# A two-layer graph network: a third attention buffer, another order of the attention tiles, and an earlier split of the next input

## The diff under test

Att tiles pass through three buffers instead of two. In the second half of the attention tiles, att, att_hi, xw_lo and xw_hi are issued in another order, as are z_hi, vb and att_hi before them. x of the next pair is split at the end of a step (x_hi on ScalarE behind the last v_hi and ahead of ab_out, x_lo on GpSimd behind the last h_lo) and no longer at the head of the next step. Step 0 is changed in the same way.

```diff
-        att = sb("att", [2, N])
+        att = sb("att", [3, N])
...
 # ScalarE
                 def xw_and_att_hi():
-                    for g in range(5, 8):
-                        if new:
-                            xw_hi_tile(p, 2 * g - 10)
-                            xw_hi_tile(p, 2 * g - 9)
-                        att_hi_tile(q, g)
-                        if g == 5:
-                            vb_tile(q, 7)
+                    att_hi_tile(q, 5)
+                    vb_tile(q, 7)
                     if new:
-                        xw_hi_tile(p, 6)
-                        xw_hi_tile(p, 7)
+                        xw_hi_tile(p, 0)
+                    att_hi_tile(q, 6)
+                    if new:
+                        xw_hi_tile(p, 1)
+                        xw_hi_tile(p, 2)
+                    att_hi_tile(q, 7)
+                    if new:
+                        for k in range(3, 8):
+                            xw_hi_tile(p, k)
...
                 elif l0:
-                    z_hi_tile(0)
-                    if new:
-                        x_hi_tile(0)
-                    z_hi_tile(1)
-                    if new:
-                        x_hi_tile(1)
-                    z_hi_tile(2)
+                    for g in range(3):
+                        z_hi_tile(g)
                     vb_tile(q, 0)
                     vb_tile(q, 1)
                     z_hi_tile(3)
-                    for g in range(5):
-                        att_hi_tile(q, g)
-                        if g != 2:
-                            z_hi_tile(g + 4 if g < 2 else g + 3)
-                        vb_tile(q, g + 2)
+                    att_hi_tile(q, 0)
+                    z_hi_tile(4)
+                    vb_tile(q, 2)
+                    att_hi_tile(q, 1)
+                    z_hi_tile(5)
+                    vb_tile(q, 3)
+                    att_hi_tile(q, 2)
+                    vb_tile(q, 4)
+                    z_hi_tile(6)
+                    att_hi_tile(q, 3)
+                    vb_tile(q, 5)
+                    att_hi_tile(q, 4)
+                    z_hi_tile(7)
+                    vb_tile(q, 6)
                     xw_and_att_hi()
...
                 v_hi_tile(3)
+                if r + 1 in range(PAIRS):
+                    x_hi_tile(r + 1, 0)
+                    x_hi_tile(r + 1, 1)
                 if new:
                     ab_out_rows()
...
 # VectorE
-                wait(dve, s["att_lo_done"], 8 * q + g - 1)
+                wait(dve, s["att_lo_done"], 8 * q + g - 2 if g > 2 else 8 * q)
...
                 def xw_and_att():
-                    for g in range(5, 8):
-                        if new:
-                            xw_lo_tile(p, 2 * g - 10)
-                            xw_lo_tile(p, 2 * g - 9)
-                        att_tile(q, g)
+                    att_tile(q, 6)
                     if new:
-                        xw_lo_tile(p, 6)
-                        xw_lo_tile(p, 7)
+                        xw_lo_tile(p, 0)
+                        xw_lo_tile(p, 1)
+                    att_tile(q, 7)
+                    if new:
+                        for k in range(2, 8):
+                            xw_lo_tile(p, k)
...
                     att_tile(q, 0)
+                    att_tile(q, 1)
                     z_lo_tile(3)
-                    for g in range(1, 5):
-                        att_tile(q, g)
-                        z_lo_tile(g + 3)
+                    z_lo_tile(4)
+                    att_tile(q, 2)
+                    z_lo_tile(5)
+                    att_tile(q, 3)
+                    att_tile(q, 4)
+                    z_lo_tile(6)
+                    att_tile(q, 5)
+                    z_lo_tile(7)
                     xw_and_att()
...
 # GpSimd: split_x(pair) is the x_lo subtraction of both samples, taken out of the head of the step
+                if at(p, 0):
+                    split_x(r)
...
                             h_lo_tile(q, k)
+                if p >= 0 and r + 1 in range(PAIRS):
+                    split_x(r + 1)
```

More of the change, by code:

```diff
@@ L706, in att_hi_tile @@
                 act.wait_ge(s["att_done"], 8 * q + g + 1)
-                act.activation(att_hi[:, g // NC, g % NC, :], att[:, g % 2, :], ACT.Copy)\
+                act.activation(att_hi[:, g // NC, g % NC, :], att[:, g % 3, :], ACT.Copy)\
                    .then_inc(s["att_hi_done"], 1)
@@ L824, in k_scale, with x_hi_tile @@
                                        scale=s_l[:, k:k + 1]).then_inc(s["kl_done"], 1)
-                def x_hi_tile(j):
+                def x_hi_tile(pair, j):
                     if j == 0:
-                        act.wait_ge(x_landed(r), x_count(r))
-                        act.wait_ge(s["wx_mm"], 8 * r)
-                    act.activation(x_hi[:, j], x_of(r)[:, j], ACT.Copy).then_inc(s["x_hi_done"], 1)
+                        act.wait_ge(x_landed(pair), x_count(pair))
+                        act.wait_ge(s["wx_mm"], 8 * pair)
+                    act.activation(x_hi[:, j], x_of(pair)[:, j], ACT.Copy).then_inc(s["x_hi_done"], 1)
                 def h_hi_tile(k):
@@ L895, in step @@
                     vb_tile(1, 1)
-                    x_hi_tile(0)
+                    x_hi_tile(r, 0)
                     for g in range(5):
                         att_hi_tile(1, g)
+                        z_hi_tile(g + 3)
                         vb_tile(1, g + 2)
-                        z_hi_tile(g + 3)
                         if g == 1:
-                            x_hi_tile(1)
+                            x_hi_tile(r, 1)
                     xw_and_att_hi()
@@ L1240, in att_tile @@
                     dve.wait_ge(s["den_sum_done"], 8 * (q - 1))
-                wait(dve, s["att_lo_done"], 8 * q + g - 1)
-                dve.scalar_tensor_tensor(out=att[:, g % 2, :], in0=a_row[:, j, :], scalar=u_col[:, j, n:n + 1],
+                wait(dve, s["att_lo_done"], 8 * q + g - 2 if g > 2 else 8 * q)
+                dve.scalar_tensor_tensor(out=att[:, g % 3, :], in0=a_row[:, j, :], scalar=u_col[:, j, n:n + 1],
                                          in1=vb_of(q, g), op0=ALU.mult, op1=ALU.max)\
@@ L1494, in step @@
                             constants()
+                    att_tile(1, 5)
                     z_lo_tile(7)
@@ L1640, in step, with split_x @@
                 q, r = p + 1, p + 2
-                if new and p >= 0:
-                    wait(pool, s["wx_mm"], 8 * r)
+                def split_x(pair):
+                    pool.wait_ge(s["wx_mm"], 8 * pair)
                     for j in range(2):
-                        pool.wait_ge(s["x_hi_done"], 2 * r + j + 1)
-                        pool.tensor_tensor(x_lo[:, j], x_of(r)[:, j], x_hi[:, j], ALU.subtract)\
+                        pool.wait_ge(s["x_hi_done"], 2 * pair + j + 1)
+                        pool.tensor_tensor(x_lo[:, j], x_of(pair)[:, j], x_hi[:, j], ALU.subtract)\
                             .then_inc(s["x_lo_done"], 1)
+                if at(p, 0):
+                    split_x(r)
                 if p >= 1:
@@ L1658, in step @@
                         n = (g // NC, g % NC)
-                        pool.tensor_tensor(att_lo[:, n[0], n[1], :], att[:, g % 2, :], att_hi[:, n[0], n[1], :],
+                        pool.tensor_tensor(att_lo[:, n[0], n[1], :], att[:, g % 3, :], att_hi[:, n[0], n[1], :],
                                            ALU.subtract).then_inc(s["att_lo_done"], 1)
```

## The computation

```python
# layer 0: attention over channels' graph
scores = q[:, None, :] + k[:, :, None]            # q = wq.x, k = wk.x
scores = where(scores > 0, scores, 0.01 * scores)
att = softmax(scores, -1)                         # 512 x 512 per sample
agg = einsum('bcn,bmn->bcm', x, att)
x = layernorm(x + relu(einsum('oc,bcm->bom', adj, agg) + bm))
# layer 1: h = x
A_l = relu(cosine(h W_lang)) * not_eye            # 256 x 256
A_g = exp(-dist2(h W_grav) / (2 sigma^2)) * not_eye
K = w * rows(A_l * adj) + (1 - w) * rows(A_g * adj)
x = layernorm(x + (K @ (h W_V)) @ W_O.T)
```

## Where the time went without the edit

| | before |
|---|---|
| median of 3 runs | 1074.2 us (1070.7 to 1075.14) |
| profiled execution: its time / its span | 1072.15 us / 1070.4 us |
| TensorE (PE) busy | 988.4 us, 92% |
| VectorE (DVE) busy | 777.0 us, 73% |
| ScalarE (ACT) busy | 634.4 us, 59% |
| GpSimd (POOL) busy | 396.2 us, 37% |
| mean granted TensorE clock | 0.994 of full speed |
| chain of work that ended last | PE 56%, ACT 14%, DVE 10%, issue 6%, DMA 5%, POOL 2% |

### Profiler output for the unedited kernel

The page is one execution under the profiler, slowest core; times in us unless marked ns, Lnnn a source line. Parts: engine busy times, 40 slices in busy tenths (PEclk is TensorE's granted clock), DMA queues, the critical chain, the costliest instruction groups (busy, mean ns, idle before and its releaser), DMA issues.

```text
span 1070.4 us, 17375 instructions
## 1 busy us (share of the span) xinstructions
PE 988.4 (92%) x5953; PEld 593.4 (55%) x5953; DVE 777.0 (73%) x2370; ACT 634.4 (59%) x1228; POOL 396.2 (37%) x373
## 2 busy tenths in 40 slices
PE   8897998989899898999989899898989989898997
PEld 5655746456464654646465464645646464563664
DVE  5885685958678596777859677685967769596656
ACT  2775566565666656656665665656566665656423
POOL 0424343333444334344433434333353434334301
PEclk9998999999999999999999999999999999999999
DMA  7010221404123140422414032141312314132111
GB/s 256 1 40 21 60 61 60 119 5 134 42 73 105 60 118 2 121 58 61 118 60 108 11 109 69 61 118 39 100 40 100 79 60 118 29 72 79 28 40 52
DMA packets 87655, 77.31 MB, mean 72 GB/s; under 512 B 64704, under 2 KB 65552, under 8 KB 85776
## 3 DMA queue, kind: packets, MB, share of 16 engines
q1 hardware_dynamic: 86896, 76.04, 24.7%
q10 hardware_dynamic: 672, 0.17, 0.1%
HBM read 43.52 MB, written 16.95 MB: 56 GB/s over the span
## 4 chain that ended last, share of the span: by engine, by line
PE 56%; ACT 14%; DVE 10%; issue 6%; DMA 5%; POOL 2%; ACTq 1%; DVEq 0%; POOLq 0%
PE bank L306 17%; PE bank L308 17%; PE bank L307 17%; ACT att_hi L707 4%; DMA ab_row<-ab_line 4%; ACT bank L696 3%; DVE att L1242 3%; DVE xw_lo L1167 3%; PE bank L538 2%; ACT z_hi L788 2%; POOL att_lo L1659 2%; ACT xw_hi L742 2%; DMA ab_line<-ab_out 1%; PE bank L573 1%; DVE qk L1166 1%
## 5 line engine op out<-in xcount | busy, mean ns | idle before, releaser
L1659 POOL TENSOR_TENSOR att_lo<-att,att_hi 128x512 f16<-128x512 f32 x128 | 148.9, 1164 | 164.0 <-ACT att_hi L707 162.8
L306 PE MATMUL bank<-ht_hi,z_hi 128*128 128x256 f16 x512 | 139.8, 273 | 5.0 <-ACT y L736 5.0
L307 PE MATMUL bank<-ht_lo,z_hi 128*128 128x256 f16 x512 | 139.7, 273 | 0.0
L308 PE MATMUL bank<-ht_hi,z_lo 128*128 128x256 f16 x512 | 139.7, 273 | 0.0
L1358 DVE TENSOR_TENSOR z_lo<-bank,z_hi 128x512 f16<-128x512 f32 x128 | 87.6, 685 | 60.6 <-ACT z_hi L788 60.6
L707 ACT ACTIVATE att_hi<-att 128x512 f16<-128x512 f32 x128 | 80.2, 627 | 81.5 <-DVE att L1242 80.7
L1629 POOL TENSOR_TENSOR att_lo<-h,att_hi 128x512 f16<-128x512 f32 x60 | 74.1, 1257 | 116.3 <-ACT att_hi L834 71.2
L1645 POOL TENSOR_TENSOR x_lo<-x_in,x_hi 128x1024 f16<-128x1024 f32 x28 | 59.1, 2131 | 144.4 <-ACT x_hi L830 144.4
L788 ACT ACTIVATE z_hi<-bank 128x512 f16<-128x512 f32 x128 | 75.2, 588 | 44.3 <-PE bank L308 43.9
L306 PE MATMUL bank<-att_hi,xw_hi 128*128 128x512 f16 x224 | 85.3, 381 | 15.0 <-POOL att_lo L1659 15.0
L1242 DVE SCALAR_TENSOR_TENSOR att<-ab_row,u_col,bank 128x512 f32<-128x512 f32 x120 | 88.9, 741 | 12.0 <-POOL att_lo L1659 7.1
(11 more groups left out here) (216 smaller groups left out, 2506.0 us busy)
## 6 DMA issues: line engine op xcount, KB each, us to landing
x_in<-in_x SPq DMA_DIRECT2D x16, 1024.0 KB, 5.2
out_y<-o SPq DMA_DIRECT2D x30, 512.0 KB, 5.4
ab_row<-ab_line SPq DMA_DIRECT2D x14, 1024.0 KB, 4.7
uv_row<-q_line SPq DMA_DIRECT2D x14, 512.0 KB, 4.3
agg_t<-in_wl SPq DMA_DIRECT2D x4, 256.0 KB, 3.2
y<-in_wg SPq DMA_DIRECT2D x1, 1024.0 KB, 7.8
o<-in_wv SPq DMA_DIRECT2D x1, 1024.0 KB, 9.9
h<-in_woT SPq DMA_DIRECT2D x1, 1024.0 KB, 12.1
```

The costliest lines, as they stand in the source:

```text
L306: pe.matmul(dst, ah, bh, start=(i == 0 and first), stop=False, skip_group_check=skip)
L307: pe.matmul(dst, ah, bl, start=False, stop=False, skip_group_check=skip)
L308: last = pe.matmul(dst, al, bh, start=False, stop=(i == n - 1), skip_group_check=skip)
L1659: pool.tensor_tensor(att_lo[:, n[0], n[1], :], att[:, g % 2, :], att_hi[:, n[0], n[1], :], ALU.subtract).then_inc(s["att_lo_done"], 1)
```

## Measured

New time over old: 1.0079, so slower.

The changed kernel takes 1082.66 us (median of 4 runs, 1081.67 to 1082.89), beside 1074.67 us before: a ratio of 1.0079, 95% interval 1.0051 to 1.0106. It is slower by 0.8%, where 1040 us was forecast.

A forecast was written before the change was run, and what follows sets the result against it. TensorE, busy 92% of the span, was taken to bound the kernel. Gains of 2.7 us (q_part, xw_lo) and 0.1 (att_lo) over 13 steady steps make 36 us; less a few, 1040 us, range 1030 to 1056.

The forecast's parts named there:

- x_lo on GpSimd falls into its idle stretch: End of a step, behind v_hi 3: the moved x_lo was to fit GpSimd's idle time; no cost was put on it.
- the slack of ScalarE's ab_out: ScalarE, end of a step: ab_out idles 3.40 us; two x_hi tiles of 1.05 us go in front, about 1.3 us left.
- the sum: All steady steps: 13 at 2.8 us are 36 us, less a few for steps where the order fits less well.
- the loop: Attention tiles: att waits behind xw_lo, three times round, ending in q_part; breaking it saves 1.7 + 1.0 = 2.7 us a step.
- x_hi in front of ab_out: ScalarE, end of a step: two x_hi tiles of 1.05 us ahead of ab_out, with about 1.3 us of slack left.
- the other side: End of a step: x_hi delays ab_out by 2.1 us, the loop's waits stay, 27 us more, 1101 us; chance of slower 0.03.
- The wait on att_lo: TensorE, each step: hangs on the landing of ab_row and on z_hi, which keep their places; given a gain of 0.1.

## Review

### Why the prediction was wrong

**The step that failed: that x_lo on GpSimd falls into its idle stretch at the end of the step.** GpSimd was idle there, but VectorE was not, and the two didn't run these instructions at the same time. This is the main cause of the measured slowdown. While a GpSimd x_lo instruction of 2.1 us runs, VectorE's last den row (the 128x512 instruction that sums up softmax denominators) takes 2.61 us instead of 0.75, and the instruction behind it, which makes ab_cols from the sums with 8 elements a partition, 1.72 us instead of 0.17. TensorE then waits 3.5 us for ab_cols in the first of 13 steps and 2.8 us in each of the others, 37.2 us in all. With x split at the head of the step again, and the new order and the third buffer kept, the kernel took 1028.0 us. With the x split alone moved on the old kernel it took 1118.42 us beside 1071.42. With x_lo left at its new place but released only by ab_cols it took 1028.22 us.

The Trainium skill, page "SBUF — State Buffer", section "SBUF: two separate sides", says that VectorE and GpSimd share a pair of ports under an exclusive lock, which a VectorE instruction takes in a 2-port mode, or with two inputs in SBUF against a GpSimd instruction that reads SBUF, and that whichever starts first keeps it to its end. The traces agree on the second case: the instructions with two inputs in SBUF were held (1.72 us instead of 0.17), those with one in PSUM were not (745 ns beside x_lo), and with each x_lo instruction cut in two the last den row took 1.64 us and not 2.61. Two inputs aren't the only way to be held, though: in the kernel before and after, a VectorE instruction with one input of 4 elements a partition took 1.09 us, where it otherwise takes 0.17, beside an att_lo instruction of GpSimd. Whether it ran in a 2-port mode no run here shows.

**The hold was there to be read in the trace before.** In its first steps, where vb still lies in SBUF, one att tile of VectorE met an x_lo instruction of GpSimd and took 2.21 us, where it otherwise takes 0.75. The one-input instruction stands there too, with its longest duration of 1091 ns (lines of VectorE, then GpSimd; in the last one duration ns min/median/max):

```profile
35.12 2.21 DVE L1242 SCALAR_TENSOR_TENSOR att<-ab_row,u_col,vb 128x512 f32<-128x512 f32 x1
34.22 2.57 POOL L1664 TENSOR_TENSOR x_lo<-x_in,x_hi 128x1024 f16<-128x1024 f32 x1 [0.63 <-DVE x_hi L1305]
...
L1426 DVE TENSOR_SCALAR deg_g<-deg_g x16: 170/171/1091, 130.9 to 1051.8; 128x4 f32<-128x4 f32 x16
```

**The slack that was not looked up.** The prediction examined only the slack of ScalarE's ab_out (3.40 us of idle time) and took it as the margin of the end of the step. The tight place was one link earlier. In the kernel before, TensorE's transpose of ab_cols started at 646.37 us, and VectorE's last instruction of it, 0.17 us long, at 645.75: less than half a microsecond lay between, at the end of a row of VectorE instructions with next to no gap. Anything that slowed VectorE there went straight to TensorE.

**The clock was not in the sum.** After 12 of the 13 waits for ab_cols TensorE ran at half clock for a little over 3 us. A step with such a fall takes 64.55 us and one without 62.88, so 12 falls cost about 20 us. Without them the gain of the new order (2.7 us a step) and the wait (2.8 us) would have cancelled in the steady steps: the one without a fall, of 62.88 us, stands beside a mean of 62.99 before.

**What was right: the loop.** The claim was that an att tile stood behind xw_lo 0 and 1, that xw_hi, att_hi and xw_lo chased each other three times, and that 2.7 us a step would go once the order was changed. The wait on q_part fell from 23.6 us to nothing and that on xw_lo from 18.5 to 1.1. With x split at the head of the step again and the new order kept, the shortest steady steps took 59.90 us where they had taken 62.58, a gain of 2.68, and the mean of 13 steps went from 62.99 to 60.43. That run came in at 1028 us and not at the forecast 1040 because two gains were left out of the sum. Its profiled execution was 43.6 us shorter than that of the kernel before: 33.3 us in the 13 steps, 6.2 us ahead of them, where the first ab_cols reached TensorE earlier, and 4.1 us behind them, where a wait of 2.65 us for att_lo and the fall of the clock after it were gone.

**What was right but beside the point: x_hi in front of ab_out.** About 1.3 us of slack was forecast to be left on ScalarE. With x_hi there and x_lo released by ab_cols, it was 1.51 us. So the way in which the time was said to end on the other side, x_hi holding up ab_out for 1101 us, didn't happen: the slowdown came from the other half of the same move.

**The wait on att_lo** was put at a gain of 0.1 us a step, and that was wrong in sign. In an ordinary step it grew from 0.53 us to 0.90 with the new order, wherever x was split, and stayed at 0.53 with the old one. The total of the changed kernel is lower (12.7 us for 15.0) only because three waits of 1.50 to 2.06 us of the kernel before, and the one of 2.65 us in its last step, aren't found in it. With the new order and x split at the head of the step, three steps again have a long one, of 2.09 to 2.70 us; what makes them long was not tried.

### What to carry to other kernels

Before work is moved into an idle stretch of GpSimd, look at what VectorE does there: here VectorE instructions with both inputs in SBUF and the x_lo instructions of GpSimd took turns, one waiting until the other had ended. If VectorE is on the path, let GpSimd start behind its last such instruction (1028.22 us here), put it beside instructions that read an input from PSUM, or cut it into shorter ones (1041.63 us). An instruction that takes longer than usual in one place of a trace, with the same size, is the sign to look for. And ask of the link that TensorE waits for next how much slack it has, since a wait of a few microseconds may also cost clock.

### What the runs showed of the hardware

- The hold shows as a longer duration of the held instruction. A den row of 0.75 us became 2.61, the ab_cols instruction of 8 elements a partition went from 0.17 to 1.72 us, and VectorE's busy time rose by 41 us while its work stayed the same. GpSimd was held too: its pair of x_lo instructions took 4.81 us there and 4.22 us where nothing was in its way.
- In the steady steps TensorE's clock fell only at waits of 2.34 us or more, for ab_cols or for att_lo, and never at the usual 0.9 us for att_lo or the 1.69 us for q_part, which the kernel before has in each of 13 steps. At the start of the program less was enough: in the changed kernel it fell at 86.75 us, behind waits of 1.49 and 0.49 us close together. With the new order and x split at the head of the step there was one fall in the steady steps, behind this wait for att_lo:

```profile
335.20 0.38 PE L306 MATMUL bank<-att_hi,xw_hi 128*128 128x512 f16 x1 [2.70 <-POOL att_lo L1681]
...
336.00:340.00 4.00, 4.00 (x15) 1.79 (x13) 0.81 (x2) 1.14 (x3) 1.41 (x2) 0.57 0.00 0
```

- It isn't certain to fall: one wait of 2.81 us in the changed kernel and one of 3.00 us with each x_lo instruction cut in two were followed by full clock, and of 13 waits of 2.8 us or more with only the x split moved 6 were followed by a fall. Finer windows show 0.50 inside the falls and 1.00 outside, the levels of 1.2 and 2.4 GHz. The Trainium skill, page "TensorE: Matmul & The Clock Gate", section "What's actually happening", likewise has just these two states, and here no level between them was seen to last. Why some waits of the same length were spared was not tried.
